# Closing experts in units of one expert on 128 rows, each token placed twice

## The edit

All 2,048 tokens are sorted, in two sorts: the first 12 tiles as before, the last 4 tiles in a second sort of their own that runs while the first one's units are worked off. Every token is placed twice, once among the rows of expert `h` and once among those of `h + 1`, so that a unit is one expert on 128 rows: 31 units of the first sort, 15 of the second, and no dense part. VectorE copies both weight matrices of a unit into a ring of six. A row carries its own number as a 129th column; each unit's output is scattered by those numbers to DRAM, read back in token order in two halves, and added to the attention's output. The norm of the last tiles and their sort run on VectorE.

```diff
-SORTED_TOKENS = 12
-BLOCKS = SORTED_TOKENS + 7
-UNITS, LAG_SORTED = 2 * BLOCKS, 2
+SORTED_TOKENS, LATE_TOKENS = 12, 4
+SORTED, LATE = 2 * SORTED_TOKENS + 7, 2 * LATE_TOKENS + 7
+UNITS, LAG_SORTED, RING, AHEAD_PICK = SORTED + LATE, 2, 6, 4
+ROW = 129
...
+    def next_unit(u):
         if u < UNITS:
             p["sorted_up"](u, exps.take())
         if LAG_SORTED <= u < UNITS + LAG_SORTED:
             p["sorted_down"](u - LAG_SORTED)
-        if u % 2 and 3 <= u < UNITS - 3:
-            p["pick"]((u + 3) // 2)
-        if u == UNITS + LAG_SORTED + 1:
-            for b in range(SORTED_TOKENS):
-                p["gather"](b)
-        i = u - UNITS
-        if 0 <= i < 32:
-            p["up"](i, exps.take())
-        if LAG <= i < 32 + LAG:
-            p["down"](i - LAG)
-        if i in (18, 22, 26):
-            p["added"]((i - 18) // 4)
-        if i == 32 + LAG + 3:
-            p["fold"](3, maxs.take())
+        if 2 <= u < UNITS - AHEAD_PICK:
+            p["pick"](u + AHEAD_PICK)
+        if LAG_SORTED < u <= UNITS + LAG_SORTED:
+            p["sorted_out"](u - LAG_SORTED - 1)
+
+    def closing(u):
+        G = NG - 1
+        if u == 0:
+            p["evac"](G)
+        elif u == 1:
+            p["turn"](G, maxs.take())
+        elif u == 2:
+            p["heads"](3, maxs.take())
+        elif u == 4:
+            p["project"](3, maxs.take())
+        elif u == 5:
+            p["late_norm"]()
+        elif u == 6:
+            p["choose"](3)
+        elif u == 9:
+            p["late_ranks"](maxs.take())
+        elif u == 10:
+            p["late_places"]()
+        elif u == 12:
+            for i in range(2 * LATE_TOKENS):
+                p["late_scatter"](i)
+            p["late_stage"]()
+        elif 22 <= u < 26:
+            p["late_column"](u - 22, maxs.take())
+        elif u == SORTED + LAG_SORTED + 1:
+            p["gather"]()
+        elif u in (39, 41, 43):
+            p["added"]((u - 39) // 2)
...
+    for u in range(UNITS + LAG_SORTED + 1):
+        closing(u)
+        next_unit(u)
+    p["total"]()
...
             # TensorE
             def sorted_up(u, s):
-                b, x = divmod(u, 2)
                 to = take_exp(s)
-                w.wait_ge(S("columns"), 5)
-                w.wait_ge(S("own1"), b + 1)
+                w.wait_ge(S("columns"), 16 if u < SORTED else 18 + 2 * ((u - SORTED) // 4))
+                w.wait_ge(S("own"), 2 * u + 2)
                 for j in range(4):
-                    t = e.matmul(to[:, 128 * j:128 * j + 128], own[b % 3][:, 516 * x + 128 * j:516 * x + 128 * j + 128],
-                                 columns(b), start=True, stop=True)
+                    t = e.matmul(to[:, 128 * j:128 * j + 128], own[u % RING][:, 128 * j:128 * j + 128], columns(u),
+                                 start=True, stop=True)
...
             def sorted_down(u):
                 w.wait_ge(S("e_free"), slot["hid", u])
+                if u >= 3:
+                    w.wait_ge(S("x_out"), u - 2)
...
                 for j in range(4):
+                    c = 516 + 128 * j
+                    t = e.matmul(down_sorted(u), HB3[u % 5][:, 128 * j:128 * j + 128], own[u % RING][:, c:c + 128],
+                                 start=(j == 0), stop=(j == 3))
...
             # VectorE
+            def late_norm():
+                w.wait_ge(S("h_pw"), 8)
...
+                for r in range(2):
+                    for b in range(LATE_TOKENS):
+                        e.tensor_scalar(xn3[r][:, b, 0:128], x_tok[:, 12 + b, :], mv[:, 12 + b, 0:1],
+                                        rstd[:, 12 + b:13 + b], ALU.subtract, ALU.mult).then_inc(S("h_xn"), 1)
...
+            def late_places():
+                w.wait_ge(S("tabled"), SORT_TABLES)
+                sort_places(e, w, S("late_place"), 6, late_sort, LATE_TOKENS, LATE, SORTED)
...
+            def pick(u):
...
+                if k % 4 == 0:
+                    n = min(4, of - k)
+                    e.load(picks[0:n], v["chosenI"][0:1, k:k + n])
+                x = e.snap(picks[k % 4], min_val=0, max_val=7)
+                if 3 <= u < RING:
                     w.wait_ge(S("e_full"), slot["last score"])
+                elif u >= RING:
+                    w.wait_ge(S("x_full"), u - RING + 1)
+                    w.wait_ge(S("x_out"), u - RING + 1)
-                e.tensor_copy(own[b % 3][:, 0:1032], aa[:, bass.ds(x * 516 + 6656, 1032)]).then_inc(S("own1"), 1)
+                e.tensor_copy(own[u % RING][:, 0:516], aa[:, bass.ds(x * 516 + 6656, 516)]).then_inc(S("own"), 1)
+                e.tensor_copy(own[u % RING][:, 516:1156], D2[:, bass.ds(x * 640 + 1920, 640)]).then_inc(S("own"), 1)
...
             def sorted_down(u):
                 w.wait_ge(S("x_full"), u + 1)
+                w.wait_ge(S("own"), 2 * u + 2)
+                e.scalar_tensor_tensor(out=Ys[u], in0=down_sorted(u), scalar=0.5, in1=own[u % RING][:, 1028:1156],
+                                       op0=ALU.mult, op1=ALU.add).then_inc(S("x_out"), 1)
...
             # GpSimd
-                e.tensor_copy(own[b % 3][:, 1032:2184], D2[:, bass.ds(x * 640 + 1920, 1152)]).then_inc(S("own2"), 1)
...
+            def late_scatter(i):
+                r, b = divmod(i, LATE_TOKENS)
+                w.wait_ge(S("late_place"), 6 + PLACED)
+                w.wait_ge(S("h_xn"), 12 + 2 * LATE_TOKENS)
+                w.wait_ge(S("d_xs"), 32 * SORTED_TOKENS)
+                e.indirect_dma_start(xs, bass.IndirectOffsetOnAxis(late_sort["placeI"][:, r, b:b + 1], 0), xn3[r][:, b, :],
+                                     None).then_inc(S("d_xs"), 16)
+            def sorted_out(u):
+                w.wait_ge(S("x_out"), u + 1)
...
+                e.indirect_dma_start(ys, bass.IndirectOffsetOnAxis(idsI[:, u:u + 1], 0), Ys[u], None).then_inc(
+                    S("d_ys" if u < SORTED else "d_ys3"), 16)
...
             # SyncE
+            def gather():
+                w.wait_ge(S("d_ys"), 16 * SORTED)
+                for q in range(3):
+                    for r in range(2):
+                        e.dma_start(YA[:, r, 4 * q:4 * q + 4, :], rows_of(q, r)).then_inc(S("d_ya"), 16)
...
+            def total():
+                w.wait_ge(S("d_ys3"), 16 * LATE)
+                for r in range(2):
+                    e.dma_start(YC[:, r, :, :], rows_of(3, r)).then_inc(S("d_ya"), 16)
+                w.wait_ge(S("added"), 8)
+                e.dma_start(ov[:, 12:16, :], x_tok[:, 12:16, :]).then_inc(S("d_out"), 16)
```

More of the change, by code:

```diff
@@ L290 @@
 ATT_IDLE = {name: lambda *_: None for name in (
-    "maxima", "finish", "score", "pv", "evac", "turn", "heads", "project", "choose", "flip", "gates", "up", "down", "fold",
-    "weights", "last", "ranks", "places", "scatter", "stage", "column", "pick", "sorted_up", "sorted_down", "gather", "added")}
+    "maxima", "finish", "score", "pv", "evac", "turn", "heads", "project", "choose", "weights", "halved", "last", "blank", "ranks",
+    "places", "scatter", "stage", "column", "pick", "sorted_up", "sorted_down", "sorted_out", "late_norm", "late_ranks",
+    "late_places", "late_scatter", "late_stage", "late_column", "gather", "added", "total")}
 def attention_order(p):
@@ L298, in attention_order @@
     maxs.take(FIRST)
-    unit = dict(max=AHEAD, expert=0, pv=0)
+    unit = dict(max=AHEAD, pv=0)
     done = {}
@@ L355, in after @@
             p["choose"](q)
[L356 to L362, removed]
+        elif q == 2 and last and h == 16:
+            p["ranks"](maxs.take())
         elif G == 12 and h == 2:
             p["places"]()
[L365 to L368, removed]
+        elif G == 12 and h % 2 == 0 and h >= 8:
+            p["scatter"](0, h // 2 - 4)
+        elif G == 13 and h % 2 == 0 and h < 24:
+            p["scatter"](1, h // 2)
+        elif 4 <= G < 10 and h == 9:
+            p["blank"](G - 4)
     for _ in range(LEAD_MAXIMA - AHEAD):
@@ L388, in attention_order @@
             after(G - 1, h)
[L389 to L405, removed]
+            if G == 14 and h in (27, 30):
+                p["stage"](h // 3 - 9)
+            elif G == 15 and h % 3 == 2 and h < 25:
+                p["column"](h // 3, maxs.take())
+                if h < 18:
+                    p["stage"](h // 3 + 2)
+            elif G == 15 and h in (25, 27, 28):
+                p["pick"]((25, 27, 28).index(h))
+    for x in (3, 4, 5):
+        p["pick"](x)
+    next_pv(NG, 0)
+    next_pv(NG, 1)
+    for u in range(UNITS + LAG_SORTED + 1):
+        closing(u)
+        next_unit(u)
+    p["total"]()
 def build(nc, A, out):
@@ L534, in build @@
             svp = sa("svp", [128, 4, 4])
[L535 to L539, removed]
+            eA = sa("eA", [128, 4, 8])
+            xn3 = [sa(f"xn3{r}", [128, LATE_TOKENS, ROW]) for r in range(2)]
             Pt = [aa[:, 2048 * i:2048 * i + 2048] for i in range(3)]
@@ L546, in build @@
             att = sa("att", [128, 512])[:, :]
[L548 to L565, removed]
@@ L566, in build @@
```

(247 more changed lines are left out.)

270 lines of the change are left out of this document (85 added, 185 removed).

## The computation

```python
h = jnp.mod(x_flat[:, :TOP_K].sum(axis=1).astype(jnp.int32), E)      # E = 8, TOP_K = 2
sel = jnp.stack([h, jnp.mod(h + 1, E)], axis=1)

def step(acc, params):
    e, W1e, b1e, W2e, b2e = params
    w = jnp.any(sel == e, axis=1).astype(x.dtype) / TOP_K
    y = jnp.maximum(x_flat @ W1e + b1e, 0.0) @ W2e + b2e             # 128 -> 512 -> 128
    return (acc + w[:, None] * y, None)
```

## Where the time went without the edit

| what | value |
|---|---|
| time, median of 3 runs | 1501.45 us (1501.13 to 1502.43) |
| profiled execution: time / span | 1510.52 us / 1508.8 us |
| TensorE matmul busy | 1305.4 us (87%) |
| VectorE busy | 1210.2 us (80%) |
| ScalarE busy | 1048.5 us (69%) |
| GpSimd busy | 628.7 us (42%) |
| mean granted TensorE clock | 0.925 of full speed |
| the chain that ended last | PE 52%, DVE 20%, POOL 10%, issue 9%, ACT 7% |

### Profiler output for the unedited kernel

How to read it: one execution, slowest core, us unless ns; L and a number is a source line. 1 busy time by engine, 2 the same in 40 slices (tenths; PEclk the granted TensorE clock), 3 DMA queues, 4 the chain that set the end, 5 groups by cost and what they waited for, 6 DMA issues and landing times.

```text
span 1508.8 us, 22545 instructions
## 1 busy us (share of the span) xinstructions
PE 1305.4 (87%) x8404; PEld 508.2 (34%) x8404; DVE 1210.2 (80%) x1429; ACT 1048.5 (69%) x1834; POOL 628.7 (42%) x696
## 2 busy tenths in 40 slices
PE   5555789888977997887389999999999999999998
PEld 2211334343443443323112222222222222236963
DVE  2999989988989873666699999999999999933522
ACT  5541488678737824543169998999899989997653
POOL 1889878967978854734102004000200022212330
PEclk7766889999988998999579999999999999999999
DMA  8222132213313202530222111100010000010210
GB/s 232 72 85 82 58 93 77 84 59 96 98 58 90 78 22 66 107 80 26 41 66 51 30 30 49 23 2 2 2 23 3 2 2 3 14 39 12 75 32 28
DMA packets 68728, 78.86 MB, mean 52 GB/s; under 512 B 9185, under 2 KB 44770, under 8 KB 68490
## 3 DMA queue, kind: packets, MB, share of 16 engines
q1 hardware_dynamic: 67732, 75.74, 18.3%
q0 software_dynamic: 768, 1.57, 0.4%
q10 hardware_dynamic: 118, 0.10, 0.0%
HBM read 66.04 MB, written 11.35 MB: 51 GB/s over the span
## 4 chain that ended last, share of the span: by engine, by line
PE 52%; DVE 20%; POOL 10%; issue 9%; ACT 7%; DMA 1%; ACTq 0%; DVEq 0%; POOLq 0%
DVE mx L1797 14%; PE PS L1038 13%; PE PS L1026 7%; PE PS L990 5%; PE PS L774 5%; PE PS L783 4%; POOL D L1997 3%; PE PS L1110 2%; PE PS L1125 2%; PE PS L726 2%; POOL D L2016 2%; PE PS L1146 2%; PE PS L1134 2%; PE PS L692 1%; ACT D L1266 1%
## 5 line engine op out<-in xcount | busy, mean ns | idle before, releaser
L1419 ACT ACTIVATE aa<-PS 128x512 f32<-128x512 f32 x1024 | 551.7, 598 | 50.3 <-PE PS L1026 40.2
L1797 DVE TENSOR_REDUCE mx<-PS 128x2 f32<-128x1024 f32 x480 | 551.9, 1218 | 9.9 <-PE PS L990 7.9
L1038 PE MATMUL PS<-aa,D 128*32 128x256 f32 x4096 | 322.1, 392 | 1.5 <-ACT aa L1419 0.6
L1026 PE MATMUL PS<-D 54*128 54x512 bf16 x1024 | 216.0, 390 | 9.9 <-ACT aa L1419 9.8
L990 PE MATMUL PS<-D 51*128 51x512 bf16 x960 | 194.2, 387 | 15.5 <-DVE mx L1797 13.0
L2105 POOL CAST n<-nm 16x128 bf16<-16x128 f32 x15 | 4.2, 282 | 439.1 <-ACT nm L1401 439.1
L783 PE MATMUL PS<-xnT,f_w 128*128 128x512 f32 x288 | 159.6, 649 | 7.1 <-ACT HB L1293 6.4
L1553 DVE TENSOR_TENSOR_SCAN PS<-PS,D 128x512 f32<-128x512 f32 x128 | 157.5, 1231 | 7.6
L1293 ACT ACTIVATE HB<-PS 128x512 f32<-128x512 f32 x144 | 84.0, 595 | 105.5 <-PE PS L783 98.2
L1038 PEld LDWEIGHTS PS<-aa,D 128*32 128x32 f32 x4096 | 84.2, 108 | 195.4 <-issue 153.3
L774 PE MATMUL PS<-HB,f_w 128*128 128x512 f32 x288 | 144.5, 610 | 6.1 <-DVE GO L1648 5.9
(11 more groups left out here) (354 smaller groups left out, 1661.7 us busy)
## 6 DMA issues: line engine op xcount, KB each, us to landing
D<-bc SPq DMA_DIRECT2D x128, 256.0 KB, 3.6
GB<-gd SPq DMA_DIRECT2D x32, 256.0 KB, 4.2
D<-sq SPq DMA_DIRECT2D x8, 384.0 KB, 5.7
aa<-in_L_ffn_W SPq DMA_DIRECT2D x9, 256.0 KB, 3.3
D<-in_L_ffn_W SPq DMA_DIRECT2D x9, 256.0 KB, 3.6
f_w<-in_L_ffn_experts_w SPq DMA_DIRECT2D x1, 2048.0 KB, 9.0
f_w<-in_L_ffn_experts_w SPq DMA_DIRECT2D x8, 256.0 KB, 5.6
aa<-gh SPq DMA_DIRECT2D x1, 2048.0 KB, 9.1
```

Source lines behind the costliest of these rows:

```text
L1026: e.matmul(take_exp(s + hh), KS[64 * hh:64 * hh + 54, p, 128 * kb:128 * kb + 128], QP[64 * hh:64 * hh + 54, qc % 2, p, :], start=True, sto ...
L1038: t = e.matmul(PS[32 * j:32 * j + 32, 7, cs], va[:, kb, 9 * h:9 * h + 32], Pt[K % 3][:, 512 * j + 256 * n:512 * j + 256 * n + 256], start= ...
L1419: e.activation(Pt[K % 3][:, c:c + 512], bank((s + hh) % 3), ACT.Exp).then_inc(S("e_free"), 1)
L1797: e.tensor_reduce(mx4[:, G % 2, :, pair, b, c:c + 1], max_banks(m), AX.X, ALU.max).then_inc(freed(m)[0], 1)
```

## Measured

Change in run time: -1.7%.

The changed kernel takes 1478.04 us (median of 4 runs, 1477.33 to 1481.35) where the kernel before takes 1501.94 us (4 runs, 1501.13 to 1507.3): a ratio of 0.983, 95% interval 0.9809 to 0.9852, 23.9 us by the medians.

A forecast was written before the change was run, and what follows sets the result against it. The prediction took TensorE to bound the kernel from 1376.68 us on. Of 41 us of work removed, 5 went to transposes, 5 to the tail and 10 to standing still: 21 us saved, so 1480 us, range 1467 to 1495 us.

The forecast's parts named there:

- TensorE's work, 41 us less: Closing experts: 46 units at 1.79 us, 82 us instead of 123 us, take 41 us off TensorE, all on the path.
- Transposes, 5 us given back: TensorE: 12 more early transposes and 11 more late ones, at 0.2 to 0.28 us each, cost about 5 us.
- A longer tail, 5 us: Kernel's end: scattering the last output, reading back, adding twice and storing take 11 us instead of 5.7, 5 us more.
- Standing still, 10 us, all laid to VectorE's evictions: Second sort: VectorE's norm, choosing and 29 small steps run ahead of evictions; TensorE stands still for about 10 us.
- The strongest rival: Closing units: GpSimd's scatters slow VectorE's copies, 2.6 us a unit, 140 us in all, time about 1525 us; slower given 0.07.

## Looking back

### Why the prediction was right, and where a term was off

The main cause: the closing experts were bound by TensorE, which worked there without a gap, and the change cut their matmuls from 123.1 to 82.3 us; some 16 us of that were given back elsewhere. The forecast was 1480 us for a kernel that took 1478.04 us, 23.9 us less than before. The terms below are held against the two traces, from the attention's first maximum reduction (a mark ahead of all that the change touches) to the end: 762.6 us before, 737.7 us after.

- **TensorE's work, 41 us less.** This held. The forecast took one expert on 128 rows, eight 128-column matmuls, at 1.79 us and a pair of 512-column ones at 1.72 us. The trace after shows 1.79 us again, 46 times, but for the few at the lower clock. With every unit's up matmuls issued twice, which gives TensorE 41 us back and leaves all the rest of the change, the kernel took 1513.51 us: 33 us more than the changed kernel and slightly more than the kernel before, which took 1505.07 us in runs alongside. With the weight copies alone moved to VectorE in the kernel before, it took 1506.56 us beside the same 1505.07 us: no difference that can be measured.
- **Transposes, 5 us given back.** This was too much, by about a factor of two. The stretch from the mark to the first unit, which holds the 12 added early ones, grew by 1.5 us, from 630.4 to 631.9 us. The 15 late ones took the place of eight others of the dense part, and all small matmuls of the closing stage together grew by 0.7 us. The forecast priced each at 0.2 to 0.28 us, near the 0.27 us of its record, but the records of matmuls in a row overlap: at full clock four transposes take 0.44 to 0.59 us in the chain of waits, 0.11 to 0.15 us each.
- **A longer tail, 5 us.** It came to 5.9 us: 11.6 us from the last matmul to the end where 5.7 us stood, namely the last evictions and scatters, which queue one after the other, 2.2 us of landing, 3.4 us of loading, two additions of 0.7 us, and the store.
- **Standing still, 10 us, all laid to VectorE's evictions.** It came to 7.8 us, and this is the step that failed, in its cause more than in its size. VectorE's sort did hold back the evictions, but that cost TensorE 2.4 us. The forecast gave 0.5 us of register work to each unit; the trace shows a gap of mostly 0.15 us, where the kernel before, with a load ahead of each block's copy, had 0.77 us. The changed kernel loads four units' numbers at once; that this made the gap short was not tried by itself. So VectorE needs 1.18 us for a unit, not nearly 1.79, and catches up. The larger part, 3.6 us of waiting and about 1.8 us of slower matmuls behind it, came from a chain that the forecast left out: the late rows are placed by the sort, pass through eight scatters on GpSimd at about 1.3 us each, land, and are loaded (5.65 us), and TensorE's order had their transposes ahead of this. With those transposes five units later the kernel took 1474.59 us, 5.6 us less than the changed kernel, and both the wait and the lower clock were gone.
- **The strongest rival**, at about 1525 us, was that GpSimd's scatters slow VectorE's copies as GpSimd's copies had. They hardly do: the copy of 640 columns took 0.49 us as a rule and 0.57 to 0.72 us at times, where copy beside copy had made 1.65 us of 0.70 us.

The sum was 21 us, and the traces give 24.9 us from the mark on: 40.8 less 1.5, 5.9, 7.8 and 0.7 us. The errors of the terms partly cancel; that the forecast lies 2 us from the median is luck in part, closer than its terms deserve.

### What to carry to other kernels

Where the chain runs through one engine without gaps, count that engine's work in the new order: here 41 us of matmuls came off, 25 of them arrived, and moving work between engines that were off the path brought nothing. What such a change gives back lies in new chains across engines, so follow each datum that is made late through every queue (here sort, eight scatters, landing, load, transpose) and place its consumer in the fixed order behind the moment of arrival: five units later was worth 5.6 us. Compare two traces from a common mark behind the untouched part, as the untouched stages alone differed by 7.5 us here.

### What the runs showed of the hardware

- Before the long wait TensorE ran at the granted clock 1.00 (2.4 GHz). After 3.44 us without a matmul it started again at 1416.67 us, and the clock fell only then: the stretch from 1416.70 to 1418.20 us shows 0.88 in the mean, the next one, to 1420.00 us, 0.50 (1.2 GHz), where eight records that take 0.89 us took 1.7 us. TensorE worked on without a gap, and from 1422.00 us the stretch shows 1.00 again. After the wait of 2.26 us the clock stayed at 1.00. The Trainium skill (TensorE: Matmul & The Clock Gate, "What's actually happening") says that the throttled clock is the default and that activity releases it. The trace agrees: the clock fell after the longest standstill and rose again under steady matmuls.
- The order in which a copy of VectorE's and one of GpSimd's begin decides who is slowed. In the kernel before VectorE's 1032-column copy took 1.65 us when GpSimd's had begun 0.05 us earlier (at 1411.71 us); when VectorE's began first (at 1404.60 us), it took 0.70 us, and GpSimd's, 0.27 us behind it, 1.43 us in place of 1.15 us. With GpSimd's copies gone VectorE's took 0.70 us. In the changed kernel a scatter's instruction on GpSimd took 0.96 us, and mostly 1.14 us, at most 1.36 us, when it began while such a copy of VectorE's was running. The Trainium skill (SBUF — State Buffer, "Who interferes with whom") says of GpSimd and a VectorE instruction in a 2-port mode that whichever issues first gets the shared port pair for its whole instruction and the other is blocked. The trace, which doesn't show the mode, agrees for copy against copy; against a scatter it doesn't in full, as a 640-column copy that began at 1401.69 us, during a scatter that ran from 1401.01 to 1401.97 us, took 0.57 us instead of 0.49 us, too little for a wait until the scatter's end.
